# A graph layer's edge stage: edges written out without a loop, gathers up to twelve steps ahead, four fill parts in flight, and the inverse root by square root and a Newton step

**Profiler page.** One profiled execution on the slowest core, in us unless ns is written; L12 is line 12 of the kernel. 1 busy time (PEld: TensorE's weight loads), 2 busy tenths in 40 slices (PEclk: granted clock), 3 DMA queues, 4 the chain that ended last, 5 costly groups with the idle time before them and its releaser, 6 DMA issues.

```text
span 1385.0 us, 26209 instructions
## 1 busy us (share of the span) xinstructions
PE 1103.2 (80%) x5566; PEld 860.5 (62%) x5566; DVE 1130.1 (82%) x5051; ACT 909.4 (66%) x1941; POOL 1151.3 (83%) x1217
## 2 busy tenths in 40 slices
PE   1724645445421999999999999999999999999998
PEld 1724635445421677777777777777777777777776
DVE  4825646555422999999999999999999999999993
ACT  1312212222111888888888888888888888888885
POOL 4437877777765899999999999999999999999996
PEclk9766675756655999999999999999999999999999
DMA  8994343343232122222222222222222222222221
GB/s 300 352 325 88 67 82 67 68 84 68 25 27 38 51 88 91 68 91 90 69 91 89 70 91 88 71 91 88 71 91 87 72 91 87 72 91 85 74 84 39
DMA packets 86715, 130.23 MB, mean 94 GB/s; under 512 B 21054, under 2 KB 34759, under 8 KB 86680
## 3 DMA queue, kind: packets, MB, share of 16 engines
q1 hardware_dynamic: 65816, 117.01, 25.2%
q0 software_dynamic: 20864, 12.85, 6.9%
HBM read 71.47 MB, written 58.30 MB: 94 GB/s over the span
## 4 chain that ended last, share of the span: by engine, by line
DVE 45%; issue 26%; POOL 13%; DMA 9%; PE 4%; SPq 1%; ACT 1%; DVEq 1%; POOLq 0%; ACTq 0%
POOL aggregate_table L394 8%; DVE raw L763 6%; DVE z L820 5%; DMA aggregate_table<-fill_rows 5%; DVE w L794 5%; DVE raw L787 5%; POOL xs L380 5%; DVE raw L738 4%; DVE y L722 4%; DVE x L733 3%; DVE mv L751 3%; DMA aggregate_table<-sums,where_i 2%; DVE mv L776 2%; DVE mv L801 2%; DVE var L781 1%
## 5 line engine op out<-in xcount | busy, mean ns | idle before, releaser
L507 ACT ACTIVATE hT<-ps_h,bf_all 128x512 f32<-128x512 f32 x392 | 270.9, 692 | 7.3 <-PE ps_h L884 1.1
L417 POOL TENSOR_TENSOR hT_lo<-hT,hT_hi 128x512 fp32r<-128x512 f32 x196 | 246.7, 1279 | 3.3 <-ACT hT_hi L512 3.3
L449 POOL TENSOR_SCALAR xn<-x,r,nb 128x128 f32<-128x128 f32 x392 | 206.3, 538 | 19.8 <-POOL nb L443 19.8
L394 POOL DMA_INDIRECT aggregate_table<-sums,where_i x100 | 163.7, 1637 | 54.2 <-issue 30.1
L899 PE MATMUL ps_y<-hT,wf 128*128 128x512 f32 x392 | 200.4, 593 | 1.3 <-ACT hT L507 1.3
L434 POOL TENSOR_TENSOR r<-var,neg_half 128x8 f32<-128x8 f32 x98 | 162.7, 1660 | 18.2 <-DVE var L757 9.0
L884 PE MATMUL ps_h<-xT_hi,wf_hi 128*128 128x512 f32 x392 | 171.8, 438 | 0.6 <-DVE xT_lo L746 0.6
L884 PE MATMUL ps_h<-xT_hi,wf_lo 128*128 128x512 f32 x392 | 154.8, 395 | 0.0
L884 PE MATMUL ps_h<-xT_lo,wf_hi 128*128 128x512 f32 x392 | 154.4, 394 | 0.0
L820 DVE SCALAR_TENSOR_TENSOR z<-w,r,tab 128x128 f32<-128x128 f32 x392 | 120.8, 366 | 37.4 <-DMA tab<-aggregate_table 37.2
L380 POOL DMA_INDIRECT xs<-x_dram,src_i x100 | 100.8, 1008 | 49.8 <-issue 29.2
(11 more groups left out here) (110 smaller groups left out, 2974.4 us busy)
## 6 DMA issues: line engine op xcount, KB each, us to landing
aggregate_table<-fill_rows SPq DMA_DIRECT2D x25, 1024.0 KB, 6.1
xn<-x_dram SPq DMA_DIRECT2D x98, 256.0 KB, 2.8
tab<-aggregate_table SPq DMA_DIRECT2D x98, 256.0 KB, 2.7
out_dram<-y SPq DMA_DIRECT2D x98, 256.0 KB, 2.1
dst_row_i<-dst_dram SPq DMA_DIRECT2D x24, 256.0 KB, 3.8
attr<-edge_attr_dram SPq DMA_DIRECT2D x24, 256.0 KB, 4.0
xs<-x_dram,src_i POOLq DMA_INDIRECT x100, 2.7
aggregate_table<-sums,where_i POOLq DMA_INDIRECT x100, 3.4
```

Of the source, the lines that this page charges most:

```text
L394: nc.gpsimd.indirect_dma_start(table, bass.IndirectOffsetOnAxis(where_i[k][0:parts, j:j + 1], 0), sums[k][0:parts, j, :], None, compute_op ...
L417: nc.gpsimd.tensor_tensor(hT_lo[:, c, :], hT[:, c, :], hT_hi[:, c, :].bitcast(f32), ALU.subtract).then_inc(n_gelu_lo, 1)
L449: last_xn2 = nc.gpsimd.tensor_scalar(xn2[g.slot(2)][:, j, :], x2[g.slot(2)][:, j, :], r3[:, j:j + 1], nb3[:, j:j + 1], ALU.mult, ALU.add)
L507: nc.scalar.activation(hT[:, c, :], ps_h[c % 3][:, :], ACT.Gelu, bias=bf1_all[:, c:c + 1]).then_inc(n_gelu, 1)
```

**Old kernel.**

| what | value |
|---|---|
| time, median of 3 runs | 1386.73 us (1386.53 to 1390.11) |
| span of the profiled execution, first to last instruction | 1385.0 us |
| busy: TensorE (PE) | 1103.2 us, 80% |
| busy: VectorE (DVE) | 1130.1 us, 82% |
| busy: ScalarE (ACT) | 909.4 us, 66% |
| busy: GpSimd (POOL) | 1151.3 us, 83% |
| chain that ended last: GpSimd's scatter issues, line 394 | 8% of the span |
| the same: GpSimd's gather issues, line 380 | 5% |
| the same: DMA of the fill | 5% |

**Task.**

```python
def layernorm(x, gamma, beta, eps=1e-05):
    mu = jnp.mean(x, axis=-1, keepdims=True)
    var = jnp.var(x, axis=-1, keepdims=True)
    return (x - mu) * jax.lax.rsqrt(var + eps) * gamma + beta

h = jnp.maximum(_layernorm(x, axis=-1), 0.0)
x = x + layer(h, src, dst, edge_attr)

# layer(x, src, dst, edge_attr):
xn = layernorm(x, g1, b1)
msg = jax.nn.relu(xn[src] + edge_attr)
aggr = jax.ops.segment_sum(msg, dst, num_segments=N)
h = (1.0 + eps_gin) * xn + aggr
h = jax.nn.relu(h @ Wg1 + bg1) @ Wg2 + bg2
x = x + h
xn2 = layernorm(x, g2, b2)
f = jax.nn.gelu(xn2 @ Wf1 + bf1, approximate=False) @ Wf2 + bf2
return x + f
```

**Change tried.** The loop over the edge steps is written out, so that rings of any size can be used. All `src` and `dst` indices are loaded at the start, in four DMAs. Gathered rows get 8 buffers, sums and row numbers 12. GpSimd issues the gathers of the first 12 steps, then in turn the scatter of step s and the gather of step s+12 (from step 8 on a gather waits until its buffer of eight steps before has been used). Four parts of the fill may be in flight, and they are issued three by three behind the edge loads of steps 2 to 10. The power on GpSimd goes; ScalarE takes a square root and VectorE a reciprocal and a Newton step, spread over the round of work.

```diff
+        LEAD = 12
+        ER, GR, SR = 4, 8, 12
+        FR = 4
+        src_i = sb("src_i", [P, STEPS, TILES], i32)
+        dst_i = sb("dst_i", [P, STEPS, TILES], i32)
...
-        xs = [sb(f"xs{k}", [P, TILES, P]) for k in range(2)]
+        xs = [sb(f"xs{k}", [P, TILES, P]) for k in range(GR)]
...
-        sums = [sb(f"sums{k}", [P, TILES, P]) for k in range(ER)]
+        sums = [sb(f"sums{k}", [P, TILES, P]) for k in range(SR)]
...
+        def edge_turns(period):
+            for t in range(-2, STEPS):
+                period(*(t + k if 0 <= t + k < STEPS else None for k in (2, 1, 0)))
...
+            def load_indices():
+                whole = (STEPS - 1) * ROWS
+                for vector, there in ((src, src_i), (dst, dst_i)):
+                    sp.dma_start(there[:, 0:STEPS - 1, :], vector[0:whole].rearrange("(s p j) -> p s j", p=P, j=TILES)).then_inc(index_in, 16)
+                    sp.dma_start(there[0:LAST_P, STEPS - 1, :], vector[whole:EDGES].rearrange("(p j) -> p j", j=TILES)).then_inc(index_in, 16)
+
             def load_edges(s):
...
-                    sp.wait_ge(es_pre, s.done(back=ER))
...
+                    sp.wait_ge(es_row, s - ER + 1)
+                    sp.wait_ge(es_attr, s - ER + 1)
...
-                if part >= 2:
-                    sp.wait_ge(table_filled[part % 2], 16 * (part // 2))
+                if part >= FR:
+                    sp.wait_ge(table_filled[part % FR], 16 * (part // FR))
...
-            fill_after = {1: (0, 2), 2: (2, 4), 3: (4, 7), 4: (7, 11), 5: (11, 18), 6: (18, FILL_PARTS)}
...
+            load_indices()
+            load_edges(0)
+            load_edges(1)
+            part = 0
+            for s in range(2, STEPS):
+                load_edges(s)
+                while part < min(FILL_PARTS, 3 * (s - 1)):
+                    fill_table(part)
+                    part += 1
+                if s == 9:
+                    load_weights()
...
             def gather_x(s):
...
+                if s == 0:
+                    pool.wait_ge(index_in, 16 * 4)
+                if s >= GR:
+                    pool.wait_ge(es_raw, s - GR + 1)
+                    pool.wait_ge(es_u, s - GR + 1)
...
-            def edge_period(load, gather, stat, message, rows, add):
-                if gather:
-                    gather_x(gather)
-                if stat:
-                    parts = parts_of(stat)
-                    pool.wait_ge(es_arg, stat.done())
-                    if stat.low >= 1:
-                        pool.wait_ge(es_pre, stat.done(back=1))
-                    nc.gpsimd.tensor_tensor(e_r[0:parts, :], e_arg[0:parts, :], neg_half[0:parts, 0:TILES], ALU.pow).then_inc(es_r, 1)
-                if add:
-                    scatter_sums(add)
-
-            edge_turns(pool, edge_period)
+            for s in range(LEAD):
+                gather_x(s)
+            for s in range(STEPS):
+                scatter_sums(s)
+                if s + LEAD < STEPS:
+                    gather_x(s + LEAD)
...
+                    nc.scalar.activation(e_root[0:parts, :], e_arg[0:parts, :], ACT.Sqrt).then_inc(es_root, 1)
...
+                    nc.vector.reciprocal(e_guess[0:parts, :], e_root[0:parts, :]).then_inc(es_guess, 1)
...
+                    nc.vector.scalar_tensor_tensor(out=e_half[0:parts, :], in0=e_arg[0:parts, :], scalar=-0.5, in1=e_guess[0:parts, :],
+                                                   op0=ALU.mult, op1=ALU.mult).then_inc(es_half, 1)
...
+                        if i == 0:
+                            dve.wait_ge(es_half, s + 1)
+                            nc.vector.tensor_tensor(e_off[0:parts, :], e_half[0:parts, :], e_guess[0:parts, :], ALU.mult).then_inc(es_off, 1)
+                        if i == 1:
+                            dve.wait_ge(es_off, s + 1)
+                            nc.vector.scalar_tensor_tensor(out=e_r[0:parts, :], in0=e_off[0:parts, :], scalar=1.5, in1=e_guess[0:parts, :],
+                                                           op0=ALU.add, op1=ALU.mult).then_inc(es_r, 1)
```

More of the change, by code:

```diff
@@ L118, in gnn_layer @@
         wf2_lo = sb("wf2_lo", [P, SPLIT, P], f32r)
-        ER = 4
-        src_i = [sb(f"src_i{k}", [P, TILES], i32) for k in range(ER)]
-        dst_i = [sb(f"dst_i{k}", [P, TILES], i32) for k in range(ER)]
+        LEAD = 12
[3 more added lines that the diff above has]
+        dst_i = sb("dst_i", [P, STEPS, TILES], i32)
+        dst_f = sb("dst_f", [P, STEPS, TILES])
         dst_row_i = [sb(f"dst_row_i{k}", [P, ROWS], i32) for k in range(ER)]
         attr = [sb(f"attr{k}", [P, TILES, P]) for k in range(ER)]
-        xs = [sb(f"xs{k}", [P, TILES, P]) for k in range(2)]
+        xs = [sb(f"xs{k}", [P, TILES, P]) for k in range(GR)]
         us = sb("us", [P, TILES, P])
@@ L138, in gnn_layer @@
         e_arg = sb("e_arg", [P, TILES])
+        e_root = sb("e_root", [P, TILES])
+        e_guess = sb("e_guess", [P, TILES])
+        e_half = sb("e_half", [P, TILES])
+        e_off = sb("e_off", [P, TILES])
         e_r = sb("e_r", [P, TILES])
-        dst_f = [sb(f"dst_f{k}", [P, TILES]) for k in range(2)]
         dst_row = sb("dst_row", [P, TILES, P])
@@ L145, in gnn_layer @@
         move = sb("move", [P, TILES])
-        where_i = [sb(f"where_i{k}", [P, TILES], i32) for k in range(ER)]
-        sums = [sb(f"sums{k}", [P, TILES, P]) for k in range(ER)]
+        where_i = [sb(f"where_i{k}", [P, TILES], i32) for k in range(SR)]
+        sums = [sb(f"sums{k}", [P, TILES, P]) for k in range(SR)]
         XR = 4
@@ L195, in gnn_layer @@
         params_in, weights_in, consts_set, ident_ready, prep = sem("params_in"), sem("weights_in"), sem("consts_set"), sem("ident_ready"), sem("prep")
-        bf1_folded, parts_ready, fill_ready, table_filled = sem("bf1_folded"), sem("parts_ready"), sem("fill_ready"), sem2("table_filled")
-        edge_in, gathered = [sem(f"edge_in_{k}") for k in range(ER)], sem2("gathered")
+        bf1_folded, parts_ready, fill_ready, table_filled = sem("bf1_folded"), sem("parts_ready"), sem("fill_ready"), [sem(f"table_filled_{k}") for k in range(FR)]
+        index_in, edge_in, gathered = sem("index_in"), [sem(f"edge_in_{k}") for k in range(ER)], [sem(f"gathered_{k}") for k in range(GR)]
         es_raw, es_mv, es_neg, es_u, es_raw2, es_mv2 = (sem(n) for n in ("es_raw", "es_mv", "es_neg", "es_u", "es_raw2", "es_mv2"))
         es_var, es_arg, es_r, es_w, es_attr, es_pre, es_msg = (sem(n) for n in ("es_var", "es_arg", "es_r", "es_w", "es_attr", "es_pre", "es_msg"))
+        es_root, es_guess, es_half, es_off = (sem(n) for n in ("es_root", "es_guess", "es_half", "es_off"))
         es_dst, es_row, es_same, es_dummy, es_cnt, es_move, es_where, es_sum, es_out = (sem(n) for n in ("es_dst", "es_row", "es_same", "es_dummy", "es_cnt", "es_move", "es_where", "es_sum", "es_out"))
@@ L220, in column @@
             return vector.rearrange("(p o) -> p o", o=1)
-        def step(q, lap=0, low=None):
-            return Turn(q, 4, lap, low)
         def group(q, lap=0, low=None):
@@ L229, in parts_of @@
         def parts_of(s):
[L231 to L247, removed]
+            return P if s < STEPS - 1 else LAST_P
+        def edge_turns(period):
+            for t in range(-2, STEPS):
+                period(*(t + k if 0 <= t + k < STEPS else None for k in (2, 1, 0)))
         def node_turns(eng, period):
@@ L281, in load_weights @@
                 sp.dma_start(wf2[:, :, :], Wf2.rearrange("(k p) n -> p k n", p=P)).then_inc(weights_in, 16)
-            def load_edges(s):
-                k, parts = s.slot(ER), parts_of(s)
-                if s.low >= ER:
-                    sp.wait_ge(es_pre, s.done(back=ER))
-                rows = bass.ds(s.row(STEPS * ROWS), parts * TILES)
-                sp.dma_start(src_i[k][0:parts, :], src[rows].rearrange("(p j) -> p j", j=TILES)).then_inc(edge_in[k], 16)
-                sp.dma_start(dst_i[k][0:parts, :], dst[rows].rearrange("(p j) -> p j", j=TILES)).then_inc(edge_in[k], 16)
+            def load_indices():
[3 more added lines that the diff above has]
+                    sp.dma_start(there[0:LAST_P, STEPS - 1, :], vector[whole:EDGES].rearrange("(p j) -> p j", j=TILES)).then_inc(index_in, 16)
+            def load_edges(s):
+                k, parts = s % ER, parts_of(s)
+                if s >= ER:
+                    sp.wait_ge(es_row, s - ER + 1)
+                    sp.wait_ge(es_attr, s - ER + 1)
+                first = s * ROWS
                 sp.dma_start(dst_row_i[k][0:parts, 0:parts * TILES],
-                             dst[rows].rearrange("(o n) -> o n", o=1).to_broadcast([parts, parts * TILES])).then_inc(edge_in[k], 16)
-                sp.dma_start(attr[k][0:parts, :, :], rows_of(edge_attr, s, parts)).then_inc(edge_in[k], 16)
+                             dst[first:first + parts * TILES].rearrange("(o n) -> o n", o=1).to_broadcast([parts, parts * TILES])).then_inc(edge_in[k], 16)
```

(195 more changed lines are left out.)

2 lines of the change are left out of this document (1 added, 1 removed).

**After the run.** The kernel now needs 2.5% less time.

The changed kernel takes 1352.32 us (median of four runs, 1351.22 to 1354.68) where the one before takes 1387.51 us (four runs): a ratio of 0.9749, 95% interval 0.9735 to 0.9763. The span of the profiled execution is 1350.2 us instead of 1385.0 us. It is faster by 35 us; 52 us had been forecast, and the time lies just above the forecast's range (1316 to 1352 us).

What follows compares the result with a forecast made beforehand. GpSimd's issuing was taken to bound the edge stage once the table is filled: 165 + 107 + about 16 = 288 us instead of about 340, 52 us less, node stage untouched. Forecast 1335 us, range 1316 to 1352.

Steps and rivals of the forecast that it cites:

- GpSimd paces the stage, not VectorE: Edge stage, table complete to node stage: GpSimd sets the pace, some 14.2 us a step; VectorE, idling 131.3 us, no limit.
- waits around the power: GpSimd's edge step before the change: about 0.7 us of waits around the power of 1.08 us.
- Twelve steps' gathers move ahead of the first scatter: Start of the edge stage: twelve steps' gathers go into time in which GpSimd waits for the fill.
- The fill ends about where it did: Before the first scatter (96.94 us): same megabytes, end a few us either way, now also waiting for edge loads 2 to 10.
- Thirteen steps with a gather, 12.7 us each: Edge stage after the first scatter: thirteen steps keep a gather beside the scatter, 13 x 12.7 = 165 us.
- Eleven steps without, 9.75 us each: Later edge steps without gathers: 9.75 us each with a landing wait of 2.5 us, 107 us together.
- The last step, 16 us: End of the edge stage: the last step, with fragmented rows, still needs about 16 us until the table can be read.
- The square root and the Newton step are free: Edge stage: Newton's small VectorE operations and the square root fall into idle time, adding nothing.
- The rival, rounds of 17 us: Computing an edge step takes 17 us, not roughly 10; scatters starve, kernel ends near 1,400 us; chance of slower 0.04.
- the forecast's sum: First scatter to first table load: 165, 107 and about 16 us make 288, against about 340 before, 52 less.

**Why the forecast was right in direction and too low by 17 us.**

The change makes the kernel 35 us faster (1387.5 to 1352.3 us) since, once the table is filled (25 DMAs write a constant row over it), GpSimd's issuing of indirect DMAs sets the pace of the edge stage, in steps without gathers together with the landing of the scatter before (the arrival of its data in the table), and the change takes work out of that sequence. From the first scatter to the start of the last step 324.2 us became 279.2 us (421.14 - 96.94, and 383.07 - 103.84). Against these 45.0 us stand a first scatter 6.9 us later and a last step 4.6 us longer. That leaves 33.5 us, and the table is read at 403.36 us instead of 436.85.

GpSimd's timeline in the kernel before shows where the 45.0 us come from: the first issue behind the last gathers, and of the last step.

```profile
358.84 1.64 POOL L394 DMA_INDIRECT aggregate_table<-sums,where_i  x1 [0.21 <-issue]
...
421.14 2.73 POOL L394 DMA_INDIRECT aggregate_table<-sums,where_i  x1 [3.47 <-issue]
```

Seven steps' gathers were out before the first scatter there, so 18 steps with a gather took 261.9 us, 14.55 each, and six without took 62.3 us, 10.4 each. In the changed kernel 13 steps with a gather took 13.2 us each and eleven without 9.8. By an estimate from these means, the five steps that no longer hold a gather bring 17 us, and the cheaper steps, without the power and the waits in front of it, 28 us.

The cause is shown by what was put back alone. With the inverse square root again as GpSimd's power, the kernel took 1366.2 us, 13.8 more: 1.07 us in each of the thirteen steps in which GpSimd also gathers. Two more were put back in a kernel that queues four of the 25 fill parts behind each step's edge loads instead of three, which took 1345.2 us. With gathers six steps ahead instead of twelve it took 1355.3 us. With rings of four instead of twelve for the sums and row numbers it took 1352.7 us, although VectorE then waited 115.6 us for landings. These three costs are not a sum: a lead of six with the power back was not tried, nor was the lead of the kernel before. The written-out loop, the early load of all indices and the number of fill parts in flight were not put back alone, so what they are worth stays open.

The steps of the forecast, one by one:

- *GpSimd paces the stage, not VectorE.* Right in the main: in the kernel without the power, bringing back most of VectorE's 131.3 us of waiting in front of its row numbers cost 7.5 us. But in the kernel before, GpSimd waited for VectorE too: 16.2 us in 17 places, for the variance from which it took the power. In the step shown, VectorE comes to that variance right after its wait for landings. The forecast priced this as waits around the power, without saying that VectorE was behind them; no run put the four-deep rings and the power back together, so what the two cost together stays open. From the kernel before, GpSimd's waits from 90 to 440 us, and VectorE's timeline in one step (GpSimd's power follows at 268.11 us):

```profile
POOL e_r L405 <- DVE e_arg L678: 16.2, 17, 3.8
```

```profile
266.00 0.16 DVE L654 TENSOR_TENSOR where_i<-move,dst_f 128x4 int32<-128x4 f32 x1 [5.76 <-DMA aggregate_table<-sums,where_i]
...
267.86 0.16 DVE L678 SCALAR_TENSOR_TENSOR e_arg<-e_var,e_mv 128x4 f32<-128x4 f32 x1
```

- *Twelve steps' gathers move ahead of the first scatter.* Seven were there already, and five were added. The counts of 13 steps with a gather and eleven without are right all the same.
- *The fill ends about where it did.* This step failed, by 6.9 us. It had been argued from the bytes of the fill alone, with a remark that it now also waits for edge loads. The 25th part was issued at 95.80 us, behind ten loads of weights, which stood behind the fill before, and the edge loads of one step in the same queue. With the parts issued four by four it went out at 84.52 us, the first scatter at 97.23 instead of 103.84 us, and the kernel took 1345.2 us: 6.6 of the 6.9 us are the order of the queue. The gathers that go out early are traffic too: with six steps of them instead of twelve, and again four by four, the first scatter went out at 91.82 us.
- *Thirteen steps with a gather, 12.7 us each.* This step failed too, by 6.3 us: they took 171.3 us instead of 165. Twelve took 13.0 us each, 3.7 us more together: the first scatter issue of a step takes 1.62 us or more and its first gather 1.02 to 1.22 us, where 1.56 and 0.98 had been reckoned for all four. The thirteenth took 15.3, 2.6 us more, because its gathers, of a step with 53 partitions, take 1.55 to 1.65 us instead of 0.94 to 1.26. The trace of before had such gathers too, of 1.56 to 1.64 us; the forecast gave all 13 steps the price of the ordinary ones.
- *Eleven steps without, 9.75 us each.* Right: 107.9 us against 107.
- *The last step, 16 us.* This step failed by 4.3 us: it took 20.3 us, with a stop of 4.73 us between its second and third scatter. In the kernel before, the same step took 15.7 us without a stop. What causes the stop stays open.
- *The square root and the Newton step are free.* Borne out as far as the edge stage goes: the first scatter waits for the fill and not for a step, and the later ones for GpSimd or a landing, but for one wait of 0.88 us for sums. The rival, rounds of 17 us that would starve the scatters, did not come: a round took about 8.5 us while the fill ran, by the starts of VectorE's operation that writes ws in the chain of waits (68.31 and 76.93 us, for instance).

The three misses add up to 17.5 us. With 0.9 us in the eleven steps that is the 18.4 us by which the table is read later than the forecast's sum has it (403.36 against 96.94 + 288); the node stage, 1.3 us shorter, gives some of it back. The mechanism held; three terms of the sum were too small. The two at the ends of the stage, where it starts and how its last step runs, were taken over from the old trace although the change moves what surrounds them.

The Trainium skill, page "Perfetto Trace Analysis", section "DMA Instruction — SWDGE (GPSIMD)", says that the end which the profiler reports for such an instruction is the end of writing descriptors, and not the end of moving the data. The traces agree that the two ends differ: a scatter's instruction lasts 1.56 us and its data land about 3.3 us after its issue. What the instruction does in its 1.56 us no run here shows. Told from the rows alone: four of them back to back cost GpSimd 7.5 us, and a step without gathers still has 2.5 us to wait for the landing of the scatter before.

The Trainium skill, page "DMA: Bandwidth & Descriptors", section "Specifications", gives 435 GB/s as the ceiling of the fabric between DMA engines and SBUF. With four parts behind each step's edge loads the engines moved 402 GB/s from 10 to 96 us. By the page's figure that is an estimated 92% of the ceiling. Told from the runs alone: GpSimd's time in front of the fill was idle, but the DMA engines' was not, and the six steps' gathers put there moved the first scatter from 91.82 to 97.23 us.

**What to carry to other kernels.**

Where one engine issues a long series of DMAs, count what stands in its sequence between two landings; here 116 us of waits brought back on another engine cost 7.5 us. But ask first whether the waiting engine makes something that the series needs: before the change it did, and GpSimd waited 16.2 us for it. Work that is moved ahead of a barrier is paid for if it loads what the barrier waits for: here the DMA engines. And look at what stands in the queue ahead of the last piece that releases the barrier: ten loads of weights, first used by VectorE some 200 us later (at 292 us), cost 7 us together with one step's edge loads.

**What the runs showed that was not expected.**

In the last step each scatter instruction takes 2.7 us instead of 1.56, in the kernel before too, though it has 53 partitions instead of 128. Its four scatters move 0.13 MB or less in thousands of small packets (3,244 of the 3,456 between 383 and 404 us are under 512 bytes).

With a lead of 12 steps GpSimd stops for 4.69 to 4.73 us between the second and the third of these issues, in all four kernels with that lead; with a lead of 6, and in the kernel before, it does not. The third issue starts at 393.57 us, just after the first two have landed: the view of DMA traffic gives them 6.9 us from issue to landing, so the second landed near 393.0 us. What holds it is not settled: no wait in the program stands there, and it was not tried apart.
